# Paired PSUM banks for the score maxima of a long attention, with the short jobs moved into the score banks

### What does this kernel compute?

```python
# q: layer norm of x (8, 100, 128); key = value = context (8, 1444, 128)
H, HK = (16, 4)                     # 16 query heads share 4 key heads
HD = 8
q = (query @ Wq).reshape(b, qlen, H, HD)
k = (key @ Wk).reshape(b, kvlen, HK, HD)
v = (value @ Wv).reshape(b, kvlen, HK, HD)
qg = q.reshape(b, qlen, HK, G, HD)
scores = jnp.einsum('bqkgd,bskd->bkgqs', qg, k) * scale
attn = jax.nn.softmax(scores, axis=-1)
out = jnp.einsum('bkgqs,bskd->bqkgd', attn, v)
x = x + out.reshape(b, qlen, H * HD) @ Wo
# then x = x + L3_ffn(layernorm(x)): two products with sign weights and a gelu
```

### What was edited?

The maxima get four banks, used as two pairs: the two products of a step go into one pair, and one VectorE instruction reduces both banks. TensorE waits, at the first product of a step, for the pair of two steps before. The bank pP is gone. Every job takes one of the three score banks; a small table, made when the program is built, gives each score and job the bank that is expected to be free first, and TensorE waits for whatever held it before. In the last unit the scores also use two banks of pM, as before, and the jobs behind the last maxima use the fourth.

```diff
-        pM = s.ps("pM", [128, 3, 512])
+        pM = s.ps("pM", [128, 4, 512])
         pS = s.ps("pS", [128, 3, 512])
         pO = s.ps("pO", [128, 512])
-        pP = s.ps("pP", [128, 512])
...
-        def score_bank(n):
-            return job_banks[n % 3 if n < MORE else (n - MORE) % 5]
...
+        JOB_READ = {"NT": 1.8, "TM": 4.8, "TURN": 1.8, "PROJ": 1.4}
+        shared = [pS[:, 0, :], pS[:, 1, :], pS[:, 2, :], pM[:, 1, :], pM[:, 2, :]]
+
+        def banks_in_turn():
+
+            bank, earlier = {}, {}
+            free, holder = [0.0] * len(shared), [None] * len(shared)
+
+            def take(item, t, until):
+                usable = 5 if t >= start(NU - 1) else 3
+                i = min(range(usable), key=lambda x: free[x])
+                bank[item], earlier[item] = shared[i], holder[i]
+                free[i], holder[i] = until, item
+
+            for t in range(LAST + 1):
+                at_step = unit_step(t)
+                if at_step is not None:
+                    for a in range(2):
+                        take(("score", 24 * at_step[0] + 2 * at_step[1] + a), t, t + 1 + 0.4 * a)
+                for job in jobs_at(t):
+                    if t >= DRAIN:
+                        bank[job] = pM[:, 3, :]
+                    else:
+                        take(job, t, t + JOB_READ[job[0]])
+            return bank, earlier
...
-                def maximum(n):
-                    b, o = n // (2 * PER), n % (2 * PER)
-                    dve.wait_ge(s_m, m_count(n + 1))
-                    v = pM[:, n % 3, 0:CW]
...
+                def maxima_of_pair(r):
+                    b, o = r // PER, r % PER
+                    dve.wait_ge(s_m, m_count(2 * r + 2))
+                    v = pM[:, r % 2 * 2:r % 2 * 2 + 2, 0:CW]
...
+                        p, i = (0, o) if o < REM_AT else (1, o - REM_AT - 2)
+                        nc.vector.tensor_reduce(NMP[:, p, i // NC4, :, i % NC4], v, AX.X, ALU.max, negate=True)\
+                          .then_inc(s_mr, 1)
...
+                def bank_read(item):
+                    holder = earlier_in_bank[item]
+                    if holder is not None and holder[0] == "score":
+                        pe.wait_ge(s_e, holder[1] + 1)
+                    elif holder is not None:
+                        pe.wait_ge(s_read, number[holder] + 1)
+
                 def fill(job):
                     if number[job] >= 1:
                         pe.wait_ge(s_read, number[job])
+                    if job in earlier_in_bank:
+                        bank_read(job)
+                    else:
+                        pe.wait_ge(s_mr, DRAIN)
+                    return bank_of[job]
...
-                    if n >= 3:
-                        pe.wait_ge(s_mr, n - 2)
+                    if o % 2 == 0 and n >= 4:
+                        pe.wait_ge(s_mr, n // 2 - 1)
...
-                    if n >= 3 and bank_reader(n):
-                        pe.wait_ge(s_e, bank_reader(n))
-                    elif n >= 3:
-                        pe.wait_ge(s_mr, 2 * DRAIN)
+                    bank_read(("score", n))
+                    if n >= 24 * (NU - 1):
+                        pe.wait_ge(s_mr, DRAIN)
```

More of the change, by code:

```diff
@@ L250, in attention_long @@
     DRAIN = PER * B
-    MORE = 24 * (NU - 1)
     IT = 4
@@ L307, in attention_long @@
         pT = [pS[:, 2, :], pO]
-        job_banks = [pS[:, i, :] for i in range(3)] + [pM[:, 1, :], pM[:, 2, :]]
-        def score_bank(n):
-            return job_banks[n % 3 if n < MORE else (n - MORE) % 5]
[L313 to L317, removed]
         def start(u):
@@ L362, in attention_long, with score_bank @@
                 number[job] = len(number)
+        JOB_READ = {"NT": 1.8, "TM": 4.8, "TURN": 1.8, "PROJ": 1.4}
[19 more added lines that the diff above has]
+            return bank, earlier
+        bank_of, earlier_in_bank = banks_in_turn()
+        def score_bank(n):
+            return bank_of["score", n]
         def key_rows(ap, a):
@@ L490, in _ @@
                 tables()
-                def maximum(n):
-                    b, o = n // (2 * PER), n % (2 * PER)
-                    dve.wait_ge(s_m, m_count(n + 1))
-                    v = pM[:, n % 3, 0:CW]
-                    if o // 2 in (REM_AT, REM_AT + 1):
-                        k = o - 2 * REM_AT
-                        nc.vector.tensor_reduce(NRP[:, b % 2, k:k + 1], v[0:64], AX.X, ALU.max, negate=True)\
+                def maxima_of_pair(r):
+                    b, o = r // PER, r % PER
+                    dve.wait_ge(s_m, m_count(2 * r + 2))
+                    v = pM[:, r % 2 * 2:r % 2 * 2 + 2, 0:CW]
+                    if o in (REM_AT, REM_AT + 1):
+                        c = 2 * (o - REM_AT)
+                        nc.vector.tensor_reduce(NRP[:, b % 2, c:c + 2], v[0:64], AX.X, ALU.max, negate=True)\
                           .then_inc(s_mr, 1)
                     else:
[L501 to L504, removed]
+                        p, i = (0, o) if o < REM_AT else (1, o - REM_AT - 2)
+                        nc.vector.tensor_reduce(NMP[:, p, i // NC4, :, i % NC4], v, AX.X, ALU.max, negate=True)\
+                          .then_inc(s_mr, 1)
                 def combine(u):
                     b, p = u // 2, u % 2
-                    dve.wait_ge(s_mr, 2 * (PER * b + (REM_AT + 2 if p == 0 else PER)))
+                    dve.wait_ge(s_mr, PER * b + (REM_AT + 2 if p == 0 else PER))
                     if u >= 2:
@@ L522, in normalised @@
                         dve.wait_ge(s_fill, number["TURN", b - 1] + 1)
+                    pP = bank_of["TM", b]
                     chain.then(nc.vector.reciprocal(rden[:, :], pP[0:T, D:D + NH]))
@@ L530, in residual @@
                     dve.wait_ge(s_fill, number["PROJ", b] + 1)
-                    nc.vector.tensor_tensor(m.X[:, b, :], m.X[:, b, :], pP[0:T, 256:256 + D], ALU.add)\
+                    nc.vector.tensor_tensor(m.X[:, b, :], m.X[:, b, :], bank_of["PROJ", b][0:T, 256:256 + D],
+                                            ALU.add)\
                       .then_inc(s_read, 1)
@@ L580, in _ @@
                     if t < PER * B:
-                        maximum(2 * t)
-                        maximum(2 * t + 1)
+                        maxima_of_pair(t)
                     for b in range(B):
@@ L669, in maxima @@
                         act.wait_ge(s_add, u - 1)
-                    nc.scalar.copy(NB[:, u % 2, :], pP[:, 0:NG * T]).then_inc(s_read, 1)
+                    nc.scalar.copy(NB[:, u % 2, :], bank_of["NT", u][:, 0:NG * T]).then_inc(s_read, 1)
                 def outT(b):
@@ L675, in outT @@
                         act.wait_ge(s_fill, number["PROJ", b - 1] + 1)
-                    nc.scalar.copy(OT[:, :], pP[:, 144:144 + T]).then_inc(s_read, 1)
+                    nc.scalar.copy(OT[:, :], bank_of["TURN", b][:, 144:144 + T]).then_inc(s_read, 1)
                 for t in range(LAST + 1):
@@ L718, in max_scores @@
                     b, o = n // (2 * PER), n % (2 * PER)
+                    bank = pM[:, n // 2 % 2 * 2 + (n % 2 if o // 2 in (REM_AT, REM_AT + 1) else 1 - o % 2), 0:CW]
                     if o == 0:
@@ L729, in max_scores @@
                         for p in range(2):
-                            nc.tensor.matmul(pM[32 * p:32 * p + 32, n % 3, 0:CW], QR[:, p, b, :],
+                            nc.tensor.matmul(bank[32 * p:32 * p + 32], QR[:, p, b, :],
                                              KS[:, b % KB, c, p, :], start=True, stop=True,
@@ L735, in max_scores @@
                         x, c, a = i // NC4, i % NC4, 1 - o % 2
-                        nc.tensor.matmul(pM[:, n % 3, 0:CW], key_rows(QS, a)[:, b, p, 128 * x:128 * x + 128],
+                        nc.tensor.matmul(bank, key_rows(QS, a)[:, b, p, 128 * x:128 * x + 128],
                                          key_rows(KS, a)[:, b % KB, c, p, :],
@@ L740, in turn_maxima @@
                 def turn_maxima(u):
-                    fill(("NT", u))
+                    pP = fill(("NT", u))
                     pe.wait_ge(s_mx, u + 1)
@@ L794, in turn @@
                 def turn(b):
-                    fill(("TURN", b))
+                    pP = fill(("TURN", b))
                     nc.tensor.transpose(pP[:, 144:144 + T], ON[:, :], m.ident[0:T, 0:T]).then_inc(s_fill, 1)
                 def project(b):
-                    fill(("PROJ", b))
+                    pP = fill(("PROJ", b))
                     nc.tensor.matmul(pP[0:T, 256:256 + D], OT[:, :], wo[:, :], start=True, stop=True)\
```

### What does the profiler show before the change?

How to read it: one execution, slowest core, us unless ns; L and a number is a source line. 1 busy time by engine, 2 the same in 40 slices (tenths; PEclk the granted TensorE clock), 3 DMA queues, 4 the chain that set the end, 5 groups by cost and what they waited for, 6 DMA issues and landing times. The chain is left out here.

```text
span 1076.1 us, 18489 instructions
## 1 busy us (share of the span) xinstructions
PE 894.8 (83%) x6288; PEld 549.2 (51%) x6294; DVE 740.2 (69%) x2034; ACT 583.9 (54%) x1772; POOL 243.5 (23%) x357
## 2 busy tenths in 40 slices
PE   6998999999798273499669799795768999999997
PEld 3346999999465131345443486482752233333333
DVE  7568778777575599376777555514558888988953
ACT  5785777777433100243535344641443777777784
POOL 5004455555200122133030000351401111111110
PEclk9699999999999586599888899996885999999999
DMA  9600000000002700100001002550202001111000
GB/s 232 160 22 1 2 2 2 1 2 2 1 1 35 88 0 2 29 2 1 1 25 32 1 1 71 171 147 16 53 16 63 20 12 24 28 28 21 2 1 16
DMA packets 76185, 35.83 MB, mean 33 GB/s; under 512 B 35236, under 2 KB 74571, under 8 KB 76092
## 3 DMA queue, kind: packets, MB, share of 16 engines
q1 hardware_dynamic: 73724, 33.61, 14.0%
q0 software_dynamic: 896, 0.63, 0.2%
q10 hardware_dynamic: 1472, 0.41, 0.2%
HBM read 24.42 MB, written 11.05 MB: 33 GB/s over the span
## 5 line engine op out<-in xcount | busy, mean ns | idle before, releaser
L503 DVE TENSOR_REDUCE L3x_NMP<-L3x_pM 128x1 f32<-128x361 f32 x384 | 178.2, 525 | 19.9 <-PE L3x_pM L736 19.1
L657 ACT ACTIVATE L3x_E<-L3x_pS 128x400 f32<-128x400 f32 (+1 forms) x375 | 164.5, 509 | 47.2 <-PE L3x_pS L760 46.1
L736 PE MATMUL L3x_pM<-ctx_tm 64*128 64x361 bf16 x384 | 103.7, 340 | 13.9 <-DVE L3x_NMP L503 9.5
L760 PE MATMUL L3x_pS<-ctx_tm 64*128 64x400 bf16 (+1 forms) x375 | 105.4, 350 | 1.6 <-POOL ctx_tm L447 1.2
L1869 ACT ACTIVATE L0x_E<-L0x_E,ctx_r 128x100 f32<-128x100 f32 x288 | 105.1, 369 | 0.5 <-DVE L0x_E L1749 0.5
L736 PEld LDWEIGHTS L3x_pM<-ctx_tm 64*128 64x128 bf16 x384 | 30.2, 96 | 109.4 <-DVE L3x_NMP L503 90.4
L777 PE MATMUL L3x_pO<-L3x_E,CT 128*32 128x400 f32 (+1 forms) x768 | 85.1, 515 | 0.6 <-ACT L3x_E L657 0.4
L1678 POOL TENSOR_TENSOR L0x_E<-L0x_E,L0x_RZ 128x1200 f32<-128x1200 f32 x24 | 52.6, 2194 | 72.3 <-DVE L0x_RZ L1774 72.3
L1995 PE MATMUL L0x_pU<-ctx_tm,L0x_E 128*100 128x129 f32 x576 | 67.8, 273 | 1.1 <-POOL L0x_E L1678 1.1
L1983 PE MATMUL L0x_pS<-L0x_QS,CT 128*128 128x100 f32 x576 | 68.4, 275 | 0.0
L1983 PEld LDWEIGHTS L0x_pS<-L0x_QS,CT 128*128 128x128 f32 x576 | 66.2, 192 | 0.4 <-ACT L0x_QS L1861 0.4
(11 more groups left out here) (706 smaller groups left out, 2122.3 us busy)
## 6 DMA issues: line engine op xcount, KB each, us to landing
ctx_tm<-in_ctx SPq DMA_DIRECT2D x8, 704.0 KB
ctx_tm<-key_terms SPq DMA_DIRECT2D x16, 270.8 KB, 4.2
key_terms<-ctx_tm SPq DMA_DIRECT2D x42, 90.2 KB
ctx_tm<-in_L_ffn_wi SPq DMA_DIRECT2D x4, 512.0 KB, 8.0
ctx_tm<-in_L_ffn_wo SPq DMA_DIRECT2D x4, 512.0 KB, 8.1
ctx_tm<-query_terms SPq DMA_DIRECT2D x16, 75.0 KB, 3.5
slots_in<-L2a_zeros SPq DMA_DIRECT2D x8, 129.0 KB
L2f_XS<-slots_in SPq DMA_DIRECT2D x4, 258.0 KB, 3.4
```

Of the source, the lines that this page charges most:

```text
L503: nc.vector.tensor_reduce(NMP[:, p, i // NC4, a, i % NC4:i % NC4 + 1], v, AX.X, ALU.max, negate=True).then_inc(s_mr, 1)
L657: nc.scalar.activation(E[0:r, n % EB, :], score_bank(n)[0:r, 0:NG * T], ACT.Exp, scale=SCALE8).then_inc(s_e, 1)
L736: nc.tensor.matmul(pM[:, n % 3, 0:CW], key_rows(QS, a)[:, b, p, 128 * x:128 * x + 128], key_rows(KS, a)[:, b % KB, c, p, :], start=True, s ...
L760: nc.tensor.matmul(score_bank(n)[0:NW[k], 0:NG * T], key_rows(KS, a)[:, b % KB, k % 4, p, 128 * (k // 4):128 * (k // 4) + NW[k]], key_rows ...
```

### What were the times without the change?

| what | us |
|---|---|
| median of three runs | 1079.68 |
| the profiled execution | 1077.89 |
| its span | 1076.1 |
| PE busy | 894.8 (83%) |
| VectorE (DVE) busy | 740.2 (69%) |
| ScalarE (ACT) busy | 583.9 (54%) |
| GpSimd (POOL) busy | 243.5 (23%) |
| reductions into NMP, x384, busy | 178.2 |
| first and last of these reductions start at | 811.7 and 1037.6 |

### Faster or slower?

Change in run time: +1.4%.

The changed kernel took 1094.85 us (median of four runs, 1093.47 to 1096.51) where the kernel before took 1079.3 us (median of four runs, 1077.5 to 1080.97): a ratio of 1.014, 95% interval 1.012 to 1.016, so 15.5 us slower. The profiled execution took 1093.47 us, its span is 1091.7 us.

What follows compares the result with a forecast made beforehand. VectorE was taken to set the pace in the last stage, with PE's work nearly as long. A gain of 8 to 9 us from pairing, less 1 to 2 us for sharing banks, gave 1072 us, range 1063 to 1082.

Steps and rivals of the forecast that it cites:

- One instruction for two maxima saves its fixed part: Last stage, VectorE's maxima reductions: a pair takes 0.84 us in place of 0.93, saving 18 us of VectorE time over 208 steps.
- Of this VectorE time, 8 to 9 us reach the end: Last stage: PE's work is nearly as long, so a batch takes 26.9 us instead of 28, 8 to 9 us in all.
- Sharing the banks costs 1 to 2 us: Jobs in score banks: a score waits for the exponential two before it, costing 0.1 to 0.3 us a batch.
- The pairs let TensorE run two steps ahead: Maxima banks: two pairs let PE run two whole steps ahead of VectorE; no size of its own.
- The way to the other side: Scores waiting for banks stretch 11.6 steps a batch by 0.25 us, 23 us against 8.5 gained: about 1094 us; slower 0.15.

### Why was the prediction wrong?

The forecast was 1072 us, range 1063 to 1082, with 0.15 for slower; the measured time is 1094.85 us, 1.4% over the kernel before. The main cause: the short jobs (the turned maxima, the sums, the transpose and the projection of a batch) now sit in the score banks, and TensorE, which works in order, stops at the next score for such a bank until VectorE or ScalarE has read the job, and that read stands in a queue behind the maxima or exponentials of its step. TensorE stood 21.4 us in a window of 195 us for these reads. With the reads moved ahead of the step's other work, and the same banks and waits, the kernel took 1076.68 us and these waits 3.9 us.

Two measures are used below: the stretch from the first to the last reduction of maxima, and the time of one batch at full clock.

- **One instruction for two maxima saves its fixed part.** Right in kind, too large in size. The forecast divided four reductions run together, 1.86 us, by four; but the last one's whole duration of 0.52 us lies in the 1.86, so they start 0.445 us apart and not 0.465. Pairs start 0.83 us apart, from four in 3.40 us with a last one of 0.91. So a pair saves 0.06 us, where 0.09 was forecast, and with the pairs alone VectorE's busy time in these reductions fell from 194.1 to 180.8 us, 13.3 us where 18 was forecast. The Trainium skill, "Perfetto Trace Analysis", section "Optimizing Scalar/DVE Operations", says that grouping into larger operations can improve throughput where the engine is saturated; this trace agrees, with 0.06 us saved by a pair.
- **Of this VectorE time, 8 to 9 us reach the end.** Right in the result. With the pairs alone (the scores with three banks to themselves, the jobs' products put over other sums and never read) the kernel took 1071.84 us, a ratio of 0.9923, which is 8.3 us. A batch took 1.1 us less, as forecast, but 27.6 in place of 28.6 and not 26.9 in place of 28: the 28 us of the forecast were the length of the window that was read, and not a batch. As the 18 us were too many, it was in part luck that what was let through came out right.
- **Sharing the banks costs 1 to 2 us.** This step failed. It was sized as a shortage for the exponentials: a score waits for the exponential two before it. Between the pairs alone and the change the stretch of maxima grew from 216.4 to 241.0 us, 24.6 us, and a batch from 27.6 to 31.5 us. The prediction never asked where the job's reader stands in its own engine's queue. Of the 24.6 us, 19.1 went when only the order of readers was changed. The table that gives out the banks takes a projection to be read 1.4 steps after it starts, and yet gives its bank to a score of the next step, as no other is expected to be free sooner; and VectorE reads it behind that step's own pair of maxima.
- **The pairs let TensorE run two steps ahead.** True of the buffers, but no help against these waits: the read of a job on VectorE stands behind maxima that TensorE makes just ahead of the score that waits. Nor are the pairs the cause. With the sharing and single maxima, in three banks, the kernel took 1104.35 us and had 18.7 us of the same waits, 0.9 to 1.2 us a time in place of 1.1 to 1.35.
- **The way to the other side** had the time, about 1094 us, but was held to be unlikely and had another mechanism, so that its time was right by luck: 0.25 us in each of 11.6 steps of a batch, for want of banks. Measured were three waits a batch of 1.1 to 1.35 us each, 3.6 us a batch. The shortage that it described is real where the scores have two banks throughout: that kernel took 1095.28 us. In the change itself it is what remains with the readers first, at most 5.5 us of the 24.6. But the two are tied, as the scores lack a bank while a job holds one. When the table held each job's bank for two more steps, no score waited for a job's reader, but 12.5 of the 24.6 us stayed.

The sum as measured, in the stretch of maxima: 225.9 us before, 9.5 less by the pairs, 24.6 more by the sharing, 241.0 us. By the batch, where TensorE's clock is granted in full throughout: 28.64 us, 1.06 less, 3.92 more, 31.50 us. In the stretch, some 2 us of the 9.5 may be the clock: before, its lower level (1.2 GHz) lasted 25.2 us of the stretch, and 21.7 with the pairs alone. The Trainium skill, "Perfetto Trace Analysis", section "Optimization Strategy", says that the same gap repeating on the engine that should be saturated can mean too little SBUF or PSUM for the next tile. The gaps here repeat once a batch for each of three jobs; but what shortened most of them was not another bank but an earlier read, 19.1 us by order alone.

### What carries over to other kernels?

When two uses are put into one pool of buffers, ask for each new wait where its releaser stands in its own engine's queue, not only how long the reading instruction is: here reads of 0.28 to 0.5 us held TensorE for 1.1 to 1.35 us. Look above all for a releaser that stands behind work that the waiting engine has only just handed over. A static table of banks that ranks them by an estimated release time can still name one that is needed sooner than that; put the short read ahead of the long work of its step, and then count banks. Test a change of two parts by each part alone: here one gave 8.3 us and the other took more than twice that. And divide a block of instructions run together only after taking off the last one's whole duration.

### What did the runs show of the hardware?

A VectorE reduction over two PSUM banks in one instruction, 128 x 722 elements, has a median duration of 911 ns, against 524 ns for 361 elements, and in a row such reductions start 0.83 us apart against 0.445. So the second bank adds 0.385 us for 361 elements more, and the fixed part that a pair saves is 0.06 us; if the step from one bank to the next has a cost of its own, it is within these 0.385 us and can't be told apart.

That scores on two banks in turn were so dear was not expected: the exponentials start 0.40 us apart (six in 2.51 us, the last one 0.50) and a score takes 0.34 us, yet the third bank was worth 2.8 us a batch. A likely reason, which no run here separates, is that the eight weighing products hold TensorE for 0.81 us every second step, and the scores behind them can't be made ahead.
